# Switch stage of a four-layer kernel: per-tile stationary weights, one load of the row tiles, scatter inside the tile loop

### What is the reference?

```python
logits = einsum('bsd,de->bse', x, router_w)            # 8 experts
probs = softmax(logits)
top1_val, top1_idx = top_k(probs, 2)[..., 0]
hid = einsum('bsd,edh->ebsh', x, up_w) * silu(einsum('bsd,edh->ebsh', x, gate_w))   # 7 experts, 512 hidden
mask = (top1_idx[None] == arange(7)[:, None, None])
routed = einsum('ebsh,ehd,ebs->bsd', hid, down_w, mask)
shid = (x @ shared_up_w) * silu(x @ shared_gate_w)
return 2.0 * top1_val[..., None] * routed + shid @ shared_down_w
# around it: x = x + layernorm(switch(layernorm(x)))
```

### Which lines change?

The weights of a tile's expert come from DRAM as one block of 128 x 1536 floats into one of eight places, eight loads ahead of the row loads and fourteen behind them. The sorted rows are loaded in six DMAs into one buffer that holds all 22 tiles (one tile fewer). Gate and up products take the weights as stationary side in 128 x 128 blocks, so their output is already turned, and the products go on to the down step without being turned back. A row carries its token number; each result tile is scattered straight to its tokens' rows, and four plain DMAs read them back. Three shared chunks lie ahead of the loop and one behind it; the shared down product comes out by token. Part of the last normalisation goes to ScalarE, and the zero fill of the row buffer comes after the first normalisation's roots on GpSimd.

```diff
-XW = E + 4
-TILES = NT + NR
+XW = E + 2
+TILES = (TOK + NR * (P - 1)) // P
+XG, YS, WS = 4, 3, 8
...
-        UG = sb("ug", [P, NR, 2, RH])
-        DW = sb("dw", [P, NR, RT, E])
+        W = [sb(f"w{i}", [P, WROW]) for i in range(WS)]
...
-            sp.dma_start(UG[:], io["ug"]).then_inc(routed_loaded, 16)
-            sp.dma_start(DW[:], io["dw"]).then_inc(routed_loaded, 16)
...
+            def load_weights(j):
+                e = sp.value_load(eid[0:1, j:j + 1], min_val=0, max_val=NR - 1)
+                if j >= WS:
+                    sp.wait_ge(y_psum, j - WS + 1)
+                sp.dma_start(W[j % WS][:], io["wts"][bass.ds(e, 1)].rearrange("a p c -> (a p) c")
+                             ).then_inc(w_in[j % WS], 16)
+            sp.wait_ge(eid_ready, 1)
+            for j in range(WS):
+                load_weights(j)
             sp.wait_ge(sorted_, 16 * NT)
...
+            for j in range(0, TILES, XG):
+                at = slice(j, min(j + XG, TILES))
+                sp.dma_start(xt[:, at], src[:, at]).then_inc(x_in[j // XG], 16)
+            for j in range(WS, TILES):
+                load_weights(j)
+            for i in range(YS):
+                sp.wait_ge(y_out[i], 16 * len(range(i, TILES, YS)))
+            tokens = ys.rearrange("(t p) e -> p t e", p=P)
+            for c in range(NCH):
+                sp.dma_start(back[:, chunk(c)], tokens[:, chunk(c)]).then_inc(returned[c], 16)
...
-            for t in range(NT):
-                pool.indirect_dma_start(back[:, t, :], None, ys, bass.IndirectOffsetOnAxis(ap=pos[:, t:t + 1], axis=0)
-                                        ).then_inc(returned[t // TPC], 16)
+            for j in range(TILES):
+                pool.wait_ge(y_ready, j + 1)
+                row = xt[:].bitcast(I32)[:, j, E + 1:E + 2]
+                pool.indirect_dma_start(ys, bass.IndirectOffsetOnAxis(ap=row, axis=0), yt[j % YS][:], None,
+                                        bounds_check=TOK - 1, oob_is_err=False).then_inc(y_out[j % YS], 16)
...
+            for c in range(NCH):
+                act.wait_ge(shift_ready, c + 1)
+                for t in range(c * TPC, (c + 1) * TPC):
+                    a = act.activation(Y[:, t, :], Y[:, t, :], ACT.Identity, bias=shift[:, t:t + 1],
+                                       scale=norms.rstd[:, 1, t:t + 1])
+                a.then_inc(scaled, 1)
...
             shared_up(1, range(RT // 2, RT))
+            shared_up(2, range(RT // 2))
             shared_down(1)
+            shared_up(2, range(RT // 2, RT))
+            shared_down(2)
...
-                pe.matmul(pg[s][:], xT[s][:], UG[:, bass.ds(e, 1), 1, :].rearrange("p a h -> p (a h)"),
-                          start=True, stop=True)
-                pe.matmul(pu[s][:], xT[s][:], UG[:, bass.ds(e, 1), 0, :].rearrange("p a h -> p (a h)"),
-                          start=True, stop=True).then_inc(ug_psum, 1)
+                for g, bank in ((1, pg[s]), (0, pu[s])):
+                    for i in range(RT):
+                        m = pe.matmul(bank[:, i * P:(i + 1) * P], W[j % WS][:, g * RH + i * P:g * RH + (i + 1) * P],
+                                      xT[s][:], start=True, stop=True)
+                m.then_inc(ug_psum, 1)
...
-                for i in range(RT):
-                    m = pe.transpose(ph[:, i, :], hid[s][:, i * P:(i + 1) * P], ident[:])
-                m.then_inc(hT2_psum, 1)
...
+            for j in range(TILES):
+                if j + 2 < TILES:
+                    turn(j + 2)
+                if j + 1 < TILES:
+                    up(j + 1)
+                else:
+                    pe.wait_ge(hid_ready, TILES - 1)
+                    shared_up(3, [0])
+                down(j)
             pe.wait_ge(hid_ready, TILES)
-            shared_up(2, range(RT))
-            shared_up(3, range(RT // 2))
-            shared_down(2)
-            shared_up(3, range(RT // 2, RT))
-            pe.wait_ge(y_ready, TILES)
-            turn_back(0)
-            turn_back(1)
+            shared_up(3, range(1, RT))
             shared_down(3)
-            turn_back(2)
-            turn_back(3)
```

More of the change, by code:

```diff
@@ L1838, in switch @@
         pg = [psum(f"pg{i}", [P, CH]) for i in range(2)]
[L1839 to L1844, removed]
+        px_, py_ = psum("px", [P, CH]), [psum(f"py{i}", [P, CH]) for i in range(2)]
+        pr_ = psum("pr", [P, CH])
+        px, py = px_[:, 0:P], [b[:, 0:E] for b in py_]
+        front = [px_, py_[0]]
+        w_in = [sem(f"w_in{i}") for i in range(WS)]
         loaded, cleared, zero_ready = sem("loaded"), sem("cleared"), sem("zero_ready")
@@ L1854, in switch, with chunk, uses @@
             sem("sh_psum"), sem("sh_silu"), sem("sh_gated"), sem("sd_psum"), sem("sd_read"))
-        x_in = [sem(f"x_in{i}") for i in range(4)]
+        x_in = [sem(f"x_in{i}") for i in range(-(-TILES // XG))]
         xT_psum, xT_ready, ug_psum, silu_ready, hid_ready = (
             sem("xT_psum"), sem("xT_ready"), sem("ug_psum"), sem("silu_ready"), sem("hid_ready"))
[L1858 to L1862, removed]
+        y_psum, y_ready, y_out = sem("y_psum"), sem("y_ready"), [sem(f"y_out{i}") for i in range(YS)]
+        blank, returned = sem("blank"), [sem(f"returned{i}") for i in range(NCH)]
+        shift_ready, scaled, final_ready, out_done = (
+            sem("shift_ready"), sem("scaled"), sem("final_ready"), sem("out_done"))
         dve_step, pool_step = sem("dve_step"), sem("pool_step")
         block = ctx.enter_context(nc.Block())
+        def chunk(c):
+            return slice(c * TPC, (c + 1) * TPC)
+        def uses(j, n):
+            return 16 * (j // n + 1)
         @block.sync
@@ L1879, in _ @@
[L1879 to L1901, removed]
+            sp.wait_ge(zero_ready, 2)
+            sp.dma_start(xs.rearrange("(p r) c -> p (r c)", p=P), zero[:].rearrange("p r c -> p (r c)")
+                         ).then_inc(cleared, 16)
+            sp.dma_start(ys.rearrange("(p q r) c -> p q (r c)", p=P, r=2),
+                         none[:].unsqueeze(1).to_broadcast([P, NT // 2, 2 * E])).then_inc(blank, 16)
@@ L1904, in _ @@
                 sp.wait_ge(final_ready, c + 1)
-                sp.dma_start(by_tile[:, c * TPC:(c + 1) * TPC], X[:, c * TPC:(c + 1) * TPC]).then_inc(out_done, 16)
+                sp.dma_start(by_tile[:, chunk(c)], X[:, chunk(c)]).then_inc(out_done, 16)
             sp.wait_ge(out_done, 16 * NCH)
@@ L1929, in _ @@
                                         bounds_check=NROW - 1, oob_is_err=False).then_inc(sorted_, 16)
-            pool.wait_ge(y_out[0], 16 * ((TILES + 1) // 2))
-            pool.wait_ge(y_out[1], 16 * (TILES // 2))
-            pool.wait_ge(zrow_out, 16)
-            for t in range(NT):
-                pool.indirect_dma_start(back[:, t, :], None, ys, bass.IndirectOffsetOnAxis(ap=pos[:, t:t + 1], axis=0)
-                                        ).then_inc(returned[t // TPC], 16)
[L1936 to L1946, removed]
+            pool.wait_ge(blank, 16)
+            for j in range(TILES):
[4 more added lines that the diff above has]
+            for c in range(NCH):
+                at = chunk(c)
+                pool.wait_ge(norms.stats_ready, NCH + c + 1)
+                step.then(pool.tensor_scalar(norms.var_eps[:, 1, at], norms.mean_var[:, 1, at, 1], 1.0, EPS,
+                                             ALU.mult, ALU.add))
+                step.then(pool.tensor_tensor(norms.rstd[:, 1, at], norms.var_eps[:, 1, at], norms.half[:], ALU.pow))
+                step.then(pool.tensor_tensor(shift[:, at], norms.mean_var[:, 1, at, 0], norms.rstd[:, 1, at], ALU.mult))
+                pool.tensor_scalar(shift[:, at], shift[:, at], -1.0, None, ALU.mult).then_inc(shift_ready, 1)
         @block.scalar
@@ L1965, in shared_read @@
                 act.wait_ge(sd_psum, c + 1)
[L1966 to L1979, removed]
+                act.activation(Y[:, chunk(c)], pr_[:].rearrange("p (t e) -> p t e", e=E), ACT.Copy
+                               ).then_inc(sd_read, 1)
@@ L1980, in turned @@
+            shared_silu(0, range(RT))
+            shared_silu(1, range(RT // 2))
+            shared_read(0)
+            shared_silu(1, range(RT // 2, RT))
+            shared_silu(2, range(RT // 2))
+            shared_read(1)
+            shared_silu(2, range(RT // 2, RT))
+            shared_read(2)
+            def turned(j):
                 act.wait_ge(xT_psum, j + 1)
-                if not (isinstance(j, int) and j < 2):
+                if j >= 2:
                     act.wait_ge(ug_psum, j - 1)
-                act.activation(xT[s][:], px, ACT.Copy).then_inc(xT_ready, 1)
@@ L1985, in silu @@
-            def silu(j, s):
+                act.activation(xT[j % 2][:], px, ACT.Copy).then_inc(xT_ready, 1)
+            def silu(j):
                 act.wait_ge(ug_psum, j + 1)
-                if not (isinstance(j, int) and j < 2):
+                if j >= 2:
                     act.wait_ge(hid_ready, j - 1)
```

(195 more changed lines are left out.)

62 lines of the change are left out of this document (27 added, 35 removed).

### Where does the old version spend its time?

One profiled execution on the slowest core, in us unless ns is written; L12 is line 12 of the kernel. 1 busy time (PEld: TensorE's weight loads), 2 busy tenths in 40 slices (PEclk: granted clock), 3 DMA queues, 4 the chain that ended last, 5 costly groups with the idle time before them and its releaser, 6 DMA issues. The chain is left out here.

```text
span 1104.3 us, 12456 instructions
## 1 busy us (share of the span) xinstructions
PE 758.2 (69%) x3866; PEld 474.6 (43%) x3867; DVE 673.3 (61%) x1368; ACT 361.4 (33%) x633; POOL 554.4 (50%) x456
## 2 busy tenths in 40 slices
PE   4578888478203989899825696467676782888994
PEld 2234444243002989898825332122222232445552
DVE  4577676568991322232219677999999968412225
ACT  3345566323100323223200157343434410223330
POOL 3965522232204577777521403899999934310024
PEclk9779999869655999999958786699999996799997
DMA  2768494060002676687334171154445104311112
GB/s 57 149 140 164 99 248 194 4 229 1 19 0 46 219 229 238 224 277 249 123 132 187 34 115 29 56 116 105 102 99 116 35 0 164 144 36 34 34 36 62
DMA packets 64928, 125.45 MB, mean 114 GB/s; under 512 B 13203, under 2 KB 39101, under 8 KB 62439
## 3 DMA queue, kind: packets, MB, share of 16 engines
q1 hardware_dynamic: 55862, 111.41, 34.8%
q0 software_dynamic: 7424, 13.32, 4.8%
q10 hardware_dynamic: 1584, 0.01, 0.1%
HBM read 99.64 MB, written 26.99 MB: 115 GB/s over the span
## 5 line engine op out<-in xcount | busy, mean ns | idle before, releaser
L1745 PE MATMUL m_acc<-m_hc,identity 128*128 128x512 f32 x256 | 127.0, 621 | 62.9 <-DVE m_hc L1620 61.2
L1450 POOL TENSOR_TENSOR m_dbu<-m_du,m_bs 128x1024 f32<-128x1024 f32 x64 | 151.7, 2401 | 3.3 <-DVE m_h L1609 3.3
L1609 DVE TENSOR_TENSOR_SCAN m_h<-m_da,m_dbu 128x1024 f32<-128x1024 f32 x64 | 144.8, 2284 | 1.6 <-ACT m_da L1521 1.6
L1069 DVE TENSOR_TENSOR e_a<-e_px,e_silu 128x480 f32<-128x480 f32 x64 | 42.1, 658 | 140.8 <-ACT e_silu L1034 140.8
L1521 ACT ACTIVATE m_da<-m_delta,m_nega 128x510 f32<-128x510 f32 x128 | 83.0, 680 | 117.8 <-DVE m_h L1609 110.0
L999 POOL DMA_INDIRECT e_g<-expert_rows,row_table x80 | 76.8, 959 | 81.2 <-POOLq L35 57.1
L451 DVE TENSOR_REDUCE a_mx<-a_s 128x2 f32<-128x512 f32 x128 | 84.0, 688 | 46.0 <-PE a_s L551 45.0
L1745 PEld LDWEIGHTS m_acc<-m_hc,identity 128*128 128x128 f32 x256 | 46.5, 194 | 135.7 <-DVE m_hc L1620 93.1
L1009 POOL DMA_INDIRECT pick_results<-e_out,row_table x80 | 79.4, 992 | 38.7 <-issue 23.1
L414 ACT ACTIVATE a_pt<-a_s 128x512 f32<-128x512 f32 x128 | 74.2, 600 | 64.1 <-PE a_s L563 62.7
L1034 ACT ACTIVATE e_silu<-e_px 128x480 f32<-128x480 f32 x64 | 36.5, 570 | 132.6 <-PE e_px L1123 132.6
(11 more groups left out here) (355 smaller groups left out, 1522.0 us busy)
## 6 DMA issues: line engine op xcount, KB each, us to landing
w<-in_w1T_dram SPq DMA_DIRECT2D x16, 1536.0 KB
m_bs<-state_inputs SPq DMA_DIRECT2D x16, 1024.0 KB, 8.1
w<-in_w2T_dram SPq DMA_DIRECT2D x16, 768.0 KB
pick_results<-a_zero SPq DMA_DIRECT2D x16, 512.0 KB, 6.7
c_z<-pick_results SPq DMA_DIRECT2D x16, 512.0 KB, 10.7
a_bounce<-a_part SPq DMA_DIRECT2D x8, 768.0 KB, 6.1
m_cs<-state_inputs SPq DMA_DIRECT2D x16, 256.0 KB, 3.3
s_ug<-in_ug_dram SPq DMA_DIRECT2D x1, 3584.0 KB
```

What stands on the lines that cost most here:

```text
L1450: pool.tensor_tensor(dBu[m % SRING][:], du[:, :, c * CH:(c + 1) * CH], row, ALU.mult).then_inc(dBu_ready, 1)
L1609: v.tensor_tensor_scan(hst[m % SRING][:].rearrange("p h t -> p (h t)"), dA[m % 2][:].rearrange("p h b t -> p (h b t)"), dBu[m % SRING][:]. ...
L1745: x = pe.matmul(acc[h][:], ident[:], hC[m % HRING][:, h, :], start=False, stop=(n == DS - 1))
```

### How fast was the old version?

| | |
|---|---|
| median of 3 runs | 1107.09 us (1100.04 to 1117.78) |
| the profiled execution's own time, its span | 1106.09 us, 1104.3 us |
| first load of the stage | 925.86 us |
| `pos` written; first and last row scatter issued | 952.1; 953.00 and 972.27 us |
| first turn of a tile to last result copy | 976.46 to 1065.95 us |
| first and last gather (`s_back`) issued | 1068.49 and 1087.29 us |
| last write of `X` ends | 1100.55 us |
| mean granted clock of TensorE | 0.869 |

### Faster or slower?

Change in run time: -3.3%.

The changed kernel takes 1074.41 us (median of 4 runs, 1065.37 to 1085.81) where the kernel before takes 1109.31 us (median of 4, 1100.04 to 1117.78). The ratio is 0.967, 95% interval 0.961 to 0.973.

What follows compares the result with a forecast made beforehand. TensorE was taken to set the pace of the tile loop. About +6 us ahead of the loop, -20 in it and -15 behind it gave about -30 us: 1077 us, range 1061 to 1091.

Steps and rivals of the forecast that it cites:

- The loop: Tile loop: 3.0 us a tile for 22 tiles, 66 us plus 1.7 us of shared work, some 20 us less.
- the 0.44 us a tile of turns: Tile loop, TensorE: turning the hidden tile costs 0.44 us a tile and goes, leaving a sum of 2.8 us.
- short products cost no more than long ones: Tile loop: sixteen short gate and up matmuls should take 1.78 us, no more than the 1.72 us now.
- the 0.2 us a tile that I had kept for waits: Tile loop: some waits are left, so 3.0 us a tile is expected where TensorE's work sums to 2.8.
- waits between engines: Old tile loop: the rest of its 3.8 us a tile beyond TensorE's own 3.16 us.
- Ahead of the loop: Before the tile loop: the third shared chunk, less time given back, makes the loop start about 6 us later.
- 10.5 us for the third shared chunk: Before the tile loop: the third shared chunk costs about 10.5 us of TensorE.
- some 4 us given back: Before the tile loop: earlier routing and removed waits give back some 4 us.
- Behind the loop: After the loop: sixteen gathers become one last scatter, four loads and one shared chunk, 23 us for 38, 15 less.
- The way it could have failed: Tile loop: down products wait out a 1.4 us hand-off in series, 4.4 us a tile, 1108 us; within 2%: 0.17.
- The weight stream: Tile loop: 0.79 MB of weights a tile, about 1.9 us at 412 GB/s, should keep up behind eight places.

### Why was the prediction right?

The main cause of the measured outcome is the tile loop, 63.5 us in place of 87.7. A forecast of about 30 us less (1077 us, 1061 to 1091) stands against a stage that is 33.3 us shorter and a median of 1074.41 us, ratio 0.967.

**The loop, forecast as 20 us less from 3.0 us a tile in place of 3.8.** About half of that step was reasoned: the 0.44 us a tile of turns go, and short products cost no more than long ones. Both held. The other half, that most of the waits would go too, was given without a cause, and that it came out is in part luck; the cause is below. The size was a little off: a tile takes 2.79 us, the bare sum of 25 matmuls of 128 columns on TensorE at 0.11 us, and the 0.2 us a tile that I had kept for waits do not exist. TensorE is busy for all 63.47 us. Sixteen short gate and up products with a new weight block each take 1.78 us, as forecast, against 1.72 us for four long ones.

**What the 24.3 us are made of.** With the weights on the moving side again, and all else as changed, the loop took 72.50 us: the stationary weights are worth 9.0 us, the turns of the hidden tile. The rest is the old loop's waits and one tile fewer, less 1.72 us of shared products that moved in. Forecast as "waits between engines", the waits were mostly a queue: SyncE's line held a result store, waiting for its result, ahead of each row load, and most of the late turns came about 2 us behind their row loads, which take 1.8 us to land. With the stores moved from that line to GpSimd, and nothing else changed, the old loop fell from 87.74 to 77.03 us and ran at 3.16 us a tile. With only the hardware loops written out it fell to 81.37 us; the two gains overlap and are not to be added. Some 1.7 us more is the clock: in the kernel before, TensorE had only two turns to do in the 3.9 us ahead of the loop, and its first gate and up products ran at the lower level, 3.41 us (978.21 to 981.62) in place of 1.72. With one tile fewer (3.2 us, less the 1.72) the parts come to about 22.8 of the 24.3 us; the rest has no run of its own.

```profile
980.00:982.00 2.00, 2.00 (x5) 0.86 (x4) 0.00 (x0) 0.13 (x1) 0.00 (x0) 0.55 0.00 0
```

The Trainium skill, "DMA: Bandwidth & Descriptors", in "Anatomy of one DMA — SWDGE (gpsimd) path", says that DMA engines do not wait on semaphores and that any such wait happens on the issuing sequencer before dispatch. That section is on transfers issued by GpSimd; here SyncE issued both, and the trace is in line with it: the row load at 1011.99 us left only behind the store at 1011.44.

**The wait named in the profile was not the one that counted.** The kernel before has TensorE waiting in the loop for these:

```profile
PE s_pg L2201 <- ACT s_xT L1983: 4.8, 7, 0.8
PE s_pg L2201 <- DVE s_hid L2082: 1.6, 3, 0.6
PE s_py L2220 <- ACT s_hidT L1995: 1.5, 2, 0.8
PE s_px L2193 <- DMA s_xt<-sorted_rows: 0.7, 1, 0.7
```

Row loads are named once, for 0.7 us, yet freeing their line took 10.7 us off the loop. The wait that is named most, for ScalarE's copy of a turned tile, is none in the code: the product waits for the copy of the tile turned before, which had long been done. What lies in between is a register load, which stands behind the turn in TensorE's program, and the turn waits for its row. Here are the turns of two tiles in the kernel before, the first with its row there in time and the second not:

```profile
1010.56 0.27 PE L2193 MATMUL s_px<-identity,s_xt 128*128 128x128 f32 x1
1010.67 1.02 PE L2201 MATMUL s_pg<-s_ug,s_xT 128*128 x2
...
1013.93 0.33 PE L2193 MATMUL s_px<-identity,s_xt 128*128 128x128 f32 x1
1014.93 1.12 PE L2201 MATMUL s_pg<-s_ug,s_xT 128*128 x2 [0.68 <-ACT s_xT L1983]
```

And the register loads (`TENSOR_LOAD`) of these two gate products, in the view by tile of the expert numbers (count, ns, first and last start):

```profile
L2197 PEldq TENSOR_LOAD <-s_eid x1: 302/302/302, 1009.7 to 1009.7; - x1
...
L2197 PEldq TENSOR_LOAD <-s_eid x1: 300/300/300, 1014.1 to 1014.1; - x1
```

In time, the load runs at 1009.7 us, 0.9 us ahead of its turn, and the product follows the turn by 0.11 us. Late, the turn comes at 1013.93 us, the load behind it at 1014.1, and the product only at 1014.93, 1.00 us behind the turn. So the two costs go together: a late row brings the register load to light, and without late rows register loads are nearly free (0.45 us in 22 tiles). With the hardware loops written out, the register load at such a turn ran 0.4 us ahead of it (988.8 and 989.20), and the product came 0.46 us behind the turn. The next row load there left 0.36 us behind a store in place of 0.55; whether that is what the hardware loops had cost was not tried apart.

**Ahead of the loop, forecast as 6 us more.** It was 5.5 us, and the terms held: 10.5 us for the third shared chunk less some 4 us given back. Measured from the stage's first load, TensorE's shared work ended at 48.5 us in the kernel before, at 56.8 in the changed one, and at 46.3 with the third chunk put back behind the loop: the chunk is 10.4 us, earlier work gives back 2.1. Another 2.8 us come from shorter waits between that work and the first gate product, 1.1 us in place of 3.9. The 10.4 us are not the price of the move, though. With the chunk put back, the loop started only 4.0 us sooner, as TensorE stood idle for 6.34 us until rows came; the part behind the loop grew by 10.45 us, and the first tiles ran at the lower clock, 2.4 us more: the move is worth 8.9 us in this kernel. The forecast counted its cost here and its gain behind the loop in separate sums, and had no term for the clock.

**Behind the loop, forecast as 15 us less.** It was 14.5 us. With results stored by tile and gathered back, this part took 37.50 us in place of 23.82, the old kernel's length within a microsecond, though one shared chunk fewer was left to do: sixteen gathers at 1.25 us each set it. So the gains of single undone parts (9.3, 13.9 and 8.9 us of stage) are not to be added: beside the gathers, the second chunk behind the loop had cost next to nothing. The part of the normalisation that went to ScalarE, and the later zero fill, were not undone alone.

**The way it could have failed**, each down product waiting out its tile's hand-off in series, 1108 us, did not happen. The gated tile of one tile is made while TensorE does the next one's gate and up products, 1.78 us against a hand-off of about 1.5 us.

**The weight stream**, 22 loads of 0.79 MB, was forecast to keep up. In the loop it did: the loop with streamed weights and the one with resident weights differ by 0.45 us (both with the weights on the moving side). Resident weights on the stationary side were not tried. Ahead of the loop the stream had a price that the forecast left out. From the last row scatter to the first row load it took 4.73 us in the changed kernel, while the first eight weight loads kept the DMA engines full (share 1.02 from 958 to 968.24 us), and 2.28 us with resident weights (share 0.16 or less), as in the kernel before:

```profile
968.24 0.97 POOL L1938 DMA_INDIRECT sorted_rows<-s_r,s_pos  x1 [0.30 <-issue]
972.97 3.14 SPq L1901 DMA_DIRECT2D s_xt<-sorted_rows  x6
```

```profile
979.32 0.97 POOL L1929 DMA_INDIRECT sorted_rows<-s_r,s_pos  x1 [0.30 <-issue]
981.60 3.13 SPq L1894 DMA_DIRECT2D s_xt<-sorted_rows  x6
```

In the changed kernel this costs nothing, because the third shared chunk keeps TensorE at work until 979.3 us.

### What carries over to other kernels?

Where a loop runs slower than the sum of its bottleneck engine, look at what stands in front of each load in its issuing engine's line: a store that waits for a result holds back every load behind it, and the profile may name the last link of the chain and not this one. A register load that runs ahead of its engine is nearly free, and one that comes to stand behind a late operand is not. If a product is turned only to feed the next product, exchange the stationary and the moving side, provided the trace shows that short products with new weights run at the pace of long ones. Work without dependences belongs where the bottleneck engine would stand idle, and its worth depends on what bounds each side.

### What did the runs show of the hardware?

Float32 matmul instructions of 128 columns, each with a new stationary block, ran at 111 ns each (8 in 0.89 us, granted clock 1.00), and those of 512 columns took 430 ns (2 in 0.86 us): short ones were 3% dearer by column. The Trainium skill, "TensorE: Matmul & The Clock Gate", in "Back-to-back issue gap", gives about 81 ns for 128 columns and 131 ns for 512 in a sustained stream, which would make short products two and a half times dearer by column. It names no float32 figure there, and here the measurement decides: by the ratio of the page's figures the sixteen gate and up instructions of a tile would have taken an estimated 4.3 us (1.72 x 4 x 81 / 131) and not 1.78.

An idle stretch of 6.34 us on TensorE was followed by about 6 us of work at the lower clock level (0.50 granted), and the changed kernel, where TensorE was idle for no more than 1.41 us at a time across the same point, ran on at 1.00.

Indirect DMAs issued by GpSimd, of 128 rows each, went out one every 1.25 to 1.28 us. The landing of the last of sixteen took about 2 us longer beside a weight stream that kept the DMA engines full (4.73 us to the next load in place of 2.28). A float32 gate product that had its register loaded behind a late turn began about 0.8 us after that load's start (1014.1 to 1014.93).
